# A two-layer graph network on 8 cores: GpSimd makes the second graph's key mask in place of VectorE

### Which function is being tuned?

```python
def _L1_gnn_ref(x, adj, Wq, Wk, Wv, Wg, bg):          # x: 16 x 512 x 256, adj: 16 x 512 x 512 int32
    q = (x @ Wq.T).reshape(b, n, NH, DK)
    k = (x @ Wk.T).reshape(b, n, NH, DK)
    v = (x @ Wv.T).reshape(b, n, NH, DK)
    scores = jnp.einsum('bqhd,bkhd->bhqk', q, k) / jnp.sqrt(jnp.float32(DK))
    mask = (adj != 0)[:, None, :, :]
    scores = jnp.where(mask, scores, -jnp.inf)
    attn = jax.nn.softmax(scores, axis=-1)
    c = jnp.einsum('bhqk,bkhd->bqhd', attn, v).reshape(b, n, h)
    gate = jax.nn.sigmoid(jnp.concatenate([c, x], axis=2) @ Wg.T + bg)
    return gate * x + (1.0 - gate) * c
x = _layernorm(x + _L0_gnn_ref(x, L0_gnn_W, L0_gnn_a, adj), axis=-1)
x = _layernorm(x + _L1_gnn_ref(x, adj, L1_gnn_Wq, L1_gnn_Wk, L1_gnn_Wv, L1_gnn_Wg, L1_gnn_bg), axis=-1)
```

### What does the change do?

The mask of graph 1 (128 x 2048, int32 to bf16) leaves VectorE's program, where it stood between the 8th and the 9th score tile of the second group, and enters GpSimd's behind `rebuild_x1T(1)`. The operation and its operands stay as they were. The one semaphore that counted both masks becomes one semaphore for each graph.

```diff
-        mask_k_made = sem("mask_k_made")
+        mask_k_made = [sem(f"mask_k_made_{n}") for n in range(B)]
...
                 if n:
-                    pe.wait_ge(mask_k_made, B)
+                    pe.wait_ge(mask_k_made[1], 1)
...
-            pe.wait_ge(mask_k_made, 1)
+            pe.wait_ge(mask_k_made[0], 1)
...
             exp_tiles(0, 0, 8, 4)
-            act.wait_ge(mask_k_made, B)
+            act.wait_ge(mask_k_made[1], 1)
             exp_tiles(0, 0, 12, 2)
...
                 dve.tensor_scalar(mask_k[:, n], adjT_in[n], 0.0, MASKED, ALU.is_equal, ALU.mult
-                                  ).then_inc(mask_k_made, 1)
+                                  ).then_inc(mask_k_made[n], 1)
...
-            max_tiles(0, 1, 2, 6)
-            make_mask_k(1)
-            max_tiles(0, 1, 8, 6)
+            max_tiles(0, 1, 2, 12)
             split_maxima(2)
...
             rebuild_x1T(0)
             rebuild_x1T(1)
+            pool.wait_ge(adjT_loaded[1], LDMA)
+            pool.tensor_scalar(mask_k[:, 1], adjT_in[1], 0.0, MASKED, ALU.is_equal, ALU.mult).then_inc(mask_k_made[1], 1)
             pool.tensor_scalar(quarter_ident[:], ident[:], 0.25, 1.0, ALU.mult, ALU.mult).then_inc(quarter_made, 1)
```

### What does the profiler show before the change?

How to read it: one execution, slowest core, us unless ns; L and a number is a source line. 1 busy time by engine, 2 the same in 40 slices (tenths; PEclk the granted TensorE clock), 3 DMA queues, 4 the chain that set the end, 5 groups by cost and what they waited for, 6 DMA issues and landing times.

```text
span 151.9 us, 2382 instructions; the slowest of 8 cores (148.2 to 151.9 us)
## 1 busy us (share of the span) xinstructions
PE 141.9 (93%) x769; PEld 95.1 (63%) x769; DVE 114.2 (75%) x302; ACT 81.3 (53%) x159; POOL 87.5 (58%) x98
## 2 busy tenths in 40 slices
PE   7999999999999999998999999989999999999840
PEld 7798998988768778673423543344465666354730
DVE  0185868778988999989626999599859709598591
ACT  3123779430635326556666973975736397554811
POOL 3301478014145950000799999999999943987430
PEclk9999999999999999999999999999999999999997
DMA  3799999600047996049405860000000000000404
GB/s 77 165 334 309 323 310 282 223 5 0 0 106 163 209 209 150 1 101 209 113 1 145 201 144 6 2 0 0 1 1 6 0 0 0 0 6 0 138 0 138
DMA packets 10050, 15.49 MB, mean 102 GB/s; under 512 B 1333, under 2 KB 3637, under 8 KB 10038
## 3 DMA queue, kind: packets, MB, share of 16 engines
q1 hardware_dynamic: 10038, 15.34, 38.0%
HBM read 7.87 MB, written 1.05 MB: 59 GB/s over the span
## 4 chain that ended last, share of the span: by engine, by line
PE 77%; DVE 9%; ACT 6%; SPq 3%; DMA 2%; issue 1%; POOLq 0%; POOL 0%; DVEq 0%; ACTq 0%
PE s_ps L487 10%; PE av_ps L543 9%; PE st_ps L524 6%; PE st_ps L626 6%; PE st_ps L515 4%; PE s_ps L439 4%; DVE s_ps L1061 4%; PE misc_ps L552 3%; PE work_ps L449 3%; SPq L318 3%; PE s_ps L586 2%; PE misc_ps L439 2%; PE s_ps L419 2%; PE work_ps L396 2%; PE st_ps L396 2%; PE work_ps L467 2%
## 5 line engine op out<-in xcount | busy, mean ns | idle before, releaser
L1327 POOL TENSOR_TENSOR probs<-probs 128x512 f32<-128x512 f32 x40 | 50.3, 1288 | 23.2 <-PE av_ps L543 22.3
L1061 DVE CUSTOM_DVE_ANT_0 s_ps<-s_ps,mask_q 128x512 f32<-128x512 f32 x64 | 44.1, 702 | 6.6 <-PE s_ps L487 6.3
L875 ACT ACTIVATE probs<-st_ps 128x512 f32<-128x512 f32 x50 | 28.7, 600 | 21.8 <-PE st_ps L524 14.7
L487 PE MATMUL s_ps<-k_stack,q_stack 96*128 96x512 f32 x64 | 27.2, 430 | 1.6 <-DVE row_max L1061 1.1
L524 PE MATMUL st_ps<-q_stack,k_stack 98*128 98x512 f32 x50 | 26.0, 534 | 0.1
L487 PEld LDWEIGHTS s_ps<-k_stack,q_stack 96*128 96x128 f32 x64 | 11.9, 188 | 15.5 <-DVE row_max L1061 10.3
L543 PE MATMUL av_ps<-probs,v 128*32 128x512 f32 x128 | 17.1, 604 | 0.0
L515 PE MATMUL st_ps<-mask_k,ident_bf 128*128 128x512 bf16 x33 | 12.8, 388 | 0.5 <-ACT xs L841 0.3
L524 PEld LDWEIGHTS st_ps<-q_stack,k_stack 98*128 98x128 f32 x50 | 9.7, 195 | 4.1 <-ACT st_ps L861 1.7
L626 PE MATMUL st_ps<-ones_row 128*128 128x128 f32 x38 | 8.8, 429 | 1.1 <-DVE minus_half L1165 1.1
L515 PEld LDWEIGHTS st_ps<-mask_k,ident_bf 128*128 128x128 bf16 x33 | 3.2, 97 | 10.5 <-ACT probs L875 6.5
(11 more groups left out here) (217 smaller groups left out, 309.6 us busy)
## 6 DMA issues: line engine op xcount, KB each, us to landing
q_stack<-q_parts SPq DMA_DIRECT2D x24, 128.0 KB, 2.4
k_stack<-xs SPq DMA_DIRECT2D x24, 128.0 KB, 2.5
probs<-in_adjT SPq DMA_DIRECT2D x2, 1024.0 KB, 12.3
adj_in<-in_adj SPq DMA_DIRECT2D x2, 1024.0 KB, 14.4
att<-in_xT SPq DMA_DIRECT2D x2, 512.0 KB, 8.7
y<-in_x SPq DMA_DIRECT2D x2, 512.0 KB, 14.6
out_x<-out_sb SPq DMA_DIRECT2D x4, 256.0 KB, 2.2
w_in<-in_w SPq DMA_DIRECT2D x1, 256.0 KB, 3.4
```

What stands on the lines that cost most here:

```text
L487: pe.matmul(s_ps[:, tile % 2, :], q_stack[0:96, n, s, qt * P:(qt + 1) * P], k_stack[0:96, n, s, :], start=True, stop=True).then_inc(s_read ...
L875: act.activation(probs[:, buffer_of(n, g, kt), h4, :], st_ps_of(tile), ACT.Exp, scale=SCALE).then_inc(probs_ready, 1)
L1061: dve.tensor_tensor_reduce(s_ps[:, tile % 2, :], s_ps[:, tile % 2, :], mask_q[:, n, i % NT, :], 1.0, 2 * MASKED, ALU.add, ALU.max, row_max ...
L1327: last = pool.tensor_tensor(probs[:, first, h4], probs[:, first, h4], probs[:, other, h4], ALU.add)
```

### How fast was the old version?

| what | value |
| --- | --- |
| time, median of 3 runs | 153.92 us (152.26 to 154.04) |
| the profiled execution's own time | 153.72 us |
| its span, slowest core (core 3) | 151.9 us |
| spans of the eight cores | 148.2 to 151.9 us |
| PE busy | 141.9 us (93%) |
| DVE busy | 114.2 us (75%) |
| ACT busy | 81.3 us (53%) |
| POOL busy | 87.5 us (58%) |
| chain that ended last | PE 77%, DVE 9%, ACT 6%, SPq 3%, DMA 2% |
| granted TensorE clock, mean of core 3 | 0.995 |

### What did the forecast say?

VectorE and TensorE were taken to run in step at 0.70 us per pair of score tiles, with the mask causing one TensorE stand. Removing it gave 153.92 - 0.72 = 153.2 us, range 151.9 to 154.4 us.

### Did it help?

Change in run time: -0.64%.

The changed kernel takes 152.74 us (median of 20 runs, 151.24 to 153.08) against 153.66 us for the kernel before (median of 20 runs, 152.26 to 154.04). The ratio is 0.9936, 95% interval 0.9918 to 0.9954: a small gain, 0.6% or about 0.98 us (0.0064 x 153.66; the two medians differ by 0.92 us), clear of the noise.

The account below looks back on a forecast made before the run.

Parts of the forecast that it names:

- VectorE has no slack at the old place: Second group's score tiles: VectorE and TensorE both need 0.70 us per step, so the 1.22 us mask makes TensorE stand.
- VectorE's wait of 1.14 us four tiles later: Two microseconds behind the stand: VectorE is ahead again, so the mask costs TensorE only that one stand.
- The gain is the stand of 0.72 us: TensorE's score matmuls: without VectorE's mask the 0.72 us stand goes, and everything behind it on TensorE can start that much earlier.
- starting value: Time of the kernel before, 153.92 us, from which the forecast subtracted 0.72 us.
- GpSimd takes the mask off the path: GpSimd behind its rebuilding: idle for 17.70 us, so a mask of about 5 us there adds nothing to the chain.
- The estimate of about 5 us: GpSimd's time for 2048 mask columns, estimated beside a two-operand operation of 4.76 us for 2048 columns.
- The strongest way to the other side: GpSimd's mask outlasts 17.70 us; at 20 us, first addition 2.6 us later, about 156.5 us; no chance of its own.
- No contention: VectorE's maximum, 0.70 us also beside GpSimd's rebuilding, is not slowed by a longer GpSimd span.
- The gain reaches the end: Behind the stand: GpSimd's additions move forward with TensorE, so the 0.72 us reaches the end; ScalarE waits may eat a part.

### Why was the prediction right, and which term was too small?

**The main cause.** The kernel gained 0.98 us (0.92 us between the medians) because VectorE no longer makes a mask of 1.22 us in a stretch where it and TensorE both need 0.70 us per score tile and TensorE soon waits for it. In the kernel before, the mask there left TensorE standing for 0.72 us. With the mask made on GpSimd and a second time on VectorE at the old place, the kernel took 153.72 us and each core, from its first row maximum in the second layer to its last ScalarE instruction, 99.13 to 99.21 us (before the change 99.15 to 99.28, after it 98.18 to 98.38): the gain was gone. With the mask on VectorE four score tiles later, where VectorE had been waiting 1.14 us for TensorE, and nothing on GpSimd, it took 152.75 us and 98.15 to 98.31 us, both as after the change. The place of the mask is the cause. Moving it to GpSimd is only one of the ways to clear that place.

**VectorE has no slack at the old place: right.** The prediction read this from two equal cadences, 0.70 us per pair of tiles on TensorE and 0.70 us per maximum on VectorE. The pair of runs above shows it, and so does a third: with the mask made twice on VectorE at the old place, TensorE's stand grew from 0.72 us to between 1.96 and 2.00 us. The prediction took VectorE's wait of 1.14 us four tiles later as a sign that VectorE was ahead again. It had not caught up: TensorE multiplies `probs` with `v` there (eight matmuls in 1.06 us), and the wait is as long without the mask (1.13 us). Work of VectorE can be put into this wait, but the wait makes up for no earlier stand.

**The gain is the stand of 0.72 us: right in kind, too small in size.** It measured 0.98 us. These are the matmuls of the kernel before on either side of the stand, which ends at 70.58 us:

```profile
69.00 0.40 PE L487 MATMUL s_ps<-k_stack,q_stack 96*128 96x512 f32 x1
...
69.28 0.59 PE L524 MATMUL st_ps<-q_stack,k_stack 98*128 98x512 f32 x1
...
71.39 0.39 PE L487 MATMUL s_ps<-k_stack,q_stack 96*128 96x512 f32 x1
```

The idle time in the trace counts from the modelled end of the last matmul before the stand, but matmuls overlap: in this stretch a matmul of 0.59 us is followed 0.42 us after its start by the next, so 0.17 us of its length is no cost in a stream and becomes one at a stand. And the matmul behind the stand takes 0.50 us instead of 0.40, with its successors 0.1 us late. From start to start the score matmuls stood 1.58 and 0.81 us apart instead of 0.70 and 0.70, which is 0.99 us. The same number comes from VectorE's side, in these maxima of the kernel before:

```profile
68.03 0.70 DVE L1061 CUSTOM_DVE_ANT_0 s_ps<-s_ps,mask_q 128x512 f32<-128x512 f32 x1
...
71.82 0.70 DVE L1061 CUSTOM_DVE_ANT_0 s_ps<-s_ps,mask_q 128x512 f32<-128x512 f32 x1
```

From the last maximum ahead of the mask to the fourth behind it VectorE took 3.79 us, and after the change 2.81 us (67.84 to 70.65 us) for the same four steps, 0.98 us less. In the Trainium skill, TensorE: Matmul & The Clock Gate, the part on what happens when a matmul is issued, the drain of one matmul is said to overlap the fill of the next; the trace agrees, with 0.59 us of length against 0.42 us of spacing. The forecast of 153.2 us was 0.46 us too high. About half of that, 0.26 us, lies in its starting value (153.92 us from three runs, against 153.66 us from twenty), and the rest in the size of this term.

**GpSimd takes the mask off the path: right, with the price too low.** The estimate of about 5 us went by a two-operand fp32 operation; the mask took 7.11 us, 5.8 times VectorE's 1.22 us. That is 3.47 ns per column of GpSimd, against 2.32 ns for the two-operand operation (4.76 us for 2048 columns) and 0.60 ns for the mask on VectorE. It cost nothing, since 17.70 us were free: 9.62 us of waiting were left, and with the mask made twice on GpSimd (14.2 us) each core still took 98.14 to 98.25 us from its first maximum to the end. In the Trainium skill, GPSIMD Engine Reference, Engine selection, one-input elementwise work on GpSimd is put at roughly line rate and two-input work at about twice VectorE's time; for this operation, from int32 to bf16 with a comparison and a product, the measurement is 5.8 times, and the measurement decides. The strongest way to the other side was a mask that outlasts GpSimd's 17.70 idle us, and 7.11 us is far from that. Its price, 2.6 us of delay and 156.5 us for a mask of 20 us, holds a slip: 20 - 17.70 is 2.3 us, which gives about 156.2 us. Nor did it count the 4.46 us for which GpSimd waits before its last additions. No run made GpSimd so late, so what such a delay costs is not shown.

**No contention: right.** VectorE's maximum took 0.70 us beside the mask on GpSimd in the changed kernel and in the run with the mask made twice on GpSimd. In the Trainium skill, SBUF - State Buffer, the part on the engine side, the port pair that VectorE and GpSimd share is an exclusive lock for VectorE operations in a two-port mode or with two SBUF inputs; the maximum reads one operand from PSUM, and by that rule it needs no lock. The 0.70 us agree with it.

**The gain reaches the end: right.** Counted from each core's first maximum, it was 1.03 us at the 25th maximum, 0.98 us at the 33rd and 0.96 us at the end. GpSimd's additions moved forward with TensorE (the first one from 22.9 to 21.9 us after the first maximum), and no later wait took back more than 0.07 us of the 1.03.

### What carries over to other kernels?

Work in an engine's program is not priced by its length but by the slack at its place: 1.22 us on VectorE cost about 1 us between the 8th and 9th score tile and nothing measurable four tiles later, where TensorE did other work meanwhile. So look first for an idle stretch in the same engine's own timeline, a few instructions on, before giving the work to another engine at 5.8 times the time. And price a stand of TensorE from start to start of like matmuls, before, across and behind it; the idle column was short by a quarter (0.72 for 0.98 us).

### What did the runs show of the hardware that was not expected?

A stand of 1.96 to 2.00 us on TensorE, in the run with two masks on VectorE at the old place, was followed on six of the eight cores by a stretch at a granted clock of 0.50 (1.2 GHz), for about 3 us on the four that lost 1.5 us and about 6 us on the two that lost 3.0 us; two cores with the same stand kept 1.00 and lost nothing more. The clock did not fall at the same moment on all six: the first matmul behind the stand took 0.79 and 0.80 us on the two, so it ran at the low clock, and 0.49 to 0.50 us on the four, whose clock fell within the next microsecond. The kernel was 4.2 us slower than before for 1.2 us more of work on VectorE. After the stand of 0.72 us in the kernel before no core lost time in this way, as its eight stretches lie within 0.13 us. Why the same stand costs one core its clock and another not is left open here. In the Trainium skill, TensorE: Matmul & The Clock Gate, What's actually happening, the clock is said to have two levels and to be set by how busy the array has been; the trace agrees as to the levels, 1.00 and 0.50. The falls came right behind a stand, which is in line with the second part.
